# Out-projection of a Mamba block as three passes over split operands, with new call orders and banks

## The edit

The gated tile and the scaled `W_out` are each split into a high part (a copy by ScalarE) and a low part (a subtraction by GpSimd or VectorE), and the out-projection runs as three passes. The lists of all four compute engines and the PSUM banks are put in another order. The buffer for the squares now lies in the place of the staged weights.

```diff
+Y_SPLIT_BY_DVE = ((1, 0), (1, 1))
...
-        sq = [sb(f"sq{c}", DI)[:, :] for c in range(TPS)]
+        y2 = [[sb(f"y{c}_{part}", DI, F32R) for part in ("hi", "lo")] for c in range(TPS)]
+        sq = [stage_io[:, n_wi + c * DI:n_wi + (c + 1) * DI] for c in range(TPS)]
...
+        def act_wo_hi(a, n):
+            a.wait_ge(wo_scaled, 1)
+            cols = slice(n * n_wo // 2, (n + 1) * n_wo // 2)
+            a.activation(WO[0][:, cols], st_wo[:, cols], ACT.Copy).then_inc(wo_split[0], 1)
+
+        def pool_wo_lo(g, n):
+            g.wait_ge(wo_split[0], n + 1)
+            cols = slice(n * n_wo // 2, (n + 1) * n_wo // 2)
+            g.tensor_tensor(WO[1][:, cols], st_wo[:, cols], WO[0][:, cols].bitcast(F32),
+                            ALU.subtract).then_inc(wo_split[1], 1)
+
+        def act_y_hi(a, s, c):
+            a.wait_ge(mx["yg"], s * TPS + c + 1)
+            if s:
+                filled(a, "O", s - 1, c)
+            a.activation(y2[c][0][:, :], yg[c][:, :], ACT.Copy).then_inc(mx["yhi"], 1)
+
+        def y_lo(eng, s, c):
+            eng.wait_ge(mx["yhi"], s * TPS + c + 1)
+            eng.tensor_tensor(y2[c][1][:, :], yg[c][:, :], y2[c][0][:, :].bitcast(F32),
+                              ALU.subtract).then_inc(mx["ylo_dve" if (s, c) in Y_SPLIT_BY_DVE else "ylo"], 1)
...
         def act_square(a, s, c):
...
+            else:
+                a.wait_ge(wo_split[1], 2)
...
         def pe_out(pe, s, c):
...
-            pe.wait_ge(wo_scaled, 1)
-            pe.wait_ge(mx["yg"], s * TPS + c + 1)
-            for q in range(NQ):
-                ins = pe.matmul(dst[:, 0:D], yg[c][:, q * P:(q + 1) * P], st_wo[:, q * D:(q + 1) * D],
-                                start=(q == 0), stop=(q == NQ - 1))
-            ins.then_inc(done, 1)
+            pe.wait_ge(wo_split[1], 2)
+            y_split(pe, s, c)
+            product(pe, dst[:, 0:D], lambda a, k: y2[c][a][:, k * P:(k + 1) * P], lambda a, k: wo2[a][:, k, :],
+                    range(NQ)).then_inc(done, 1)
```

From the lists, the end of the mixer of sequence 1 (TensorE, then VectorE):

```diff
             pe_first(pe, 2, 3)
-            pe_y(pe, 1, 1)
+            pe_second(pe, 2, 1, 0)
+            pe_ms(pe, 1, 0)
+            pe_second(pe, 2, 0, 0)
             pe_out(pe, 1, 0)
-            pe_second(pe, 2, 0, 0)
-            pe_ms(pe, 1, 0)
+            pe_ms(pe, 1, 1)
             pe_out(pe, 1, 1)
-            pe_ms(pe, 1, 1)
-            pe_second(pe, 2, 1, 0)
             pe_second(pe, 2, 0, 2)
-            pe_second(pe, 2, 1, 2)
-            pe_second(pe, 2, 1, 3)
-            pe_second(pe, 2, 0, 3)
-            pe_turn(pe, 5)
             pe_second(pe, 2, 0, 1)
             pe_second(pe, 2, 1, 1)
+            pe_second(pe, 2, 1, 2)
+            pe_turn(pe, 5)
...
             dve_gated(v, 1, 1)
+            y_lo(v, 1, 0)
+            dve_mean_square(v, 1, 0)
+            hidden_lo(v, 2, 1)
+            y_lo(v, 1, 1)
+            dve_mean_square(v, 1, 1)
             hidden_lo(v, 2, 2)
```

More of the change, by code:

```diff
@@ L135, in macaron @@
         WB = [sb(f"wb_{part}", n_wb, F32R) for part in ("hi", "lo")]
+        WO = [sb(f"wo_{part}", n_wo, F32R) for part in ("hi", "lo")]
         WI = [sb(f"wi_{part}", n_wi, F32R) for part in ("hi", "lo")]
@@ L138, in macaron @@
         wb2 = [w[:, :].rearrange("p (k n) -> p k n", k=HT) for w in WB]
+        wo2 = [w[:, :].rearrange("p (k n) -> p k n", k=NQ) for w in WO]
         wi2 = [w[:, :].rearrange("p (m k n) -> p m k n", m=NWT, k=KD) for w in WI]
@@ L244, in macaron @@
             "wo_in", "params_in", "identity_in", "consts_in", "biases_in", "gate_in", "stored"))
-        wa_split, wi_split = ([sem(f"{w}_{part}_done") for part in ("hi", "lo")] for w in ("wa", "wi"))
+        wa_split, wi_split, wo_split = ([sem(f"{w}_{part}_done") for part in ("hi", "lo")] for w in ("wa", "wi", "wo"))
         wb_hi_done, wb_lo_done = sem("wb_hi_done"), [sem(f"wb_lo{e}_done") for e in range(NEXP)]
@@ L914, in dve_gated, with y_split @@
             v.tensor_tensor(y4, y4, gs[s][:, :, c * P:(c + 1) * P], ALU.mult).then_inc(mx["yg"], 1)
+        def act_wo_hi(a, n):
[16 more added lines that the diff above has]
+                              ALU.subtract).then_inc(mx["ylo_dve" if (s, c) in Y_SPLIT_BY_DVE else "ylo"], 1)
+        def y_split(eng, s, c):
+            before = [(s2, c2) for s2 in range(NSEQ) for c2 in range(TPS) if (s2, c2) <= (s, c)]
+            by_dve = len([m for m in before if m in Y_SPLIT_BY_DVE])
+            if (s, c) in Y_SPLIT_BY_DVE:
+                eng.wait_ge(mx["ylo_dve"], by_dve)
+            else:
+                eng.wait_ge(mx["ylo"], len(before) - by_dve)
         def act_square(a, s, c):
@@ L1041, in _ @@
         def _(pe):
-            for n in range(0, 28):
+            for n in range(0, 24):
                 pe_warm(pe, n)
             pe_turn(pe, 0)
-            for n in range(28, 40):
+            for n in range(24, 40):
                 pe_warm(pe, n)
@@ L1052, in _ @@
             pe_first(pe, 0, 3)
-            pe_first(pe, 1, 2)
+            pe_second(pe, 0, 0, 0)
             pe_first(pe, 1, 1)
+            pe_second(pe, 0, 0, 1)
             pe_first(pe, 1, 0)
             pe_second(pe, 0, 1, 0)
-            pe_second(pe, 0, 0, 0)
             pe_second(pe, 0, 1, 1)
-            pe_second(pe, 0, 0, 1)
             pe_second(pe, 0, 0, 2)
@@ L1063, in _ @@
             pe_second(pe, 0, 1, 3)
+            pe_first(pe, 1, 2)
             pe_first(pe, 1, 3)
+            pe_turn(pe, 2)
             pe_second(pe, 1, 0, 0)
-            pe_second(pe, 1, 0, 1)
-            pe_turn(pe, 2)
-            pe_second(pe, 1, 1, 0)
             pe_bcdt(pe, 0)
@@ L1071, in _ @@
             pe_dt(pe, 0)
+            pe_second(pe, 1, 0, 1)
+            pe_second(pe, 1, 0, 2)
+            pe_second(pe, 1, 1, 0)
             pe_second(pe, 1, 1, 1)
-            pe_second(pe, 1, 0, 2)
+            pe_second(pe, 1, 0, 3)
             pe_second(pe, 1, 1, 2)
-            pe_second(pe, 1, 0, 3)
             pe_second(pe, 1, 1, 3)
@@ L1078, in _ @@
             pe_pair(pe, 0, 'G', 0)
+            pe_decay(pe, 0, 1, 1)
             pe_sums(pe, 0)
+            pe_decay(pe, 0, 0, 1)
             pe_decay(pe, 0, 1, 0)
-            pe_decay(pe, 0, 0, 1)
+            pe_bc(pe, 0)
             pe_decay(pe, 0, 0, 0)
-            pe_bc(pe, 0)
             pe_turn(pe, 3)
             pe_pair(pe, 0, 'G', 1)
+            pe_px(pe, 0, 0)
+            pe_px(pe, 0, 1)
             pe_bcdt(pe, 1)
-            pe_px(pe, 0, 1)
-            pe_px(pe, 0, 0)
+            pe_pair(pe, 1, 'X', 0)
             pe_dt(pe, 1)
-            pe_decay(pe, 0, 1, 1)
-            pe_pair(pe, 1, 'X', 1)
-            pe_pair(pe, 1, 'X', 0)
+            pe_state(pe, 0)
             pe_y(pe, 0, 0)
             pe_cpt(pe, 0)
-            pe_state(pe, 0)
+            pe_pair(pe, 1, 'X', 1)
+            pe_y(pe, 0, 1)
+            pe_ms(pe, 0, 0)
+            pe_pair(pe, 1, 'G', 1)
             pe_pair(pe, 1, 'G', 0)
-            pe_y(pe, 0, 1)
-            pe_pair(pe, 1, 'G', 1)
-            pe_ms(pe, 0, 0)
             pe_out(pe, 0, 0)
@@ L1102, in _ @@
             pe_out(pe, 0, 1)
+            pe_px(pe, 1, 1)
+            pe_px(pe, 1, 0)
+            pe_sums(pe, 1)
             pe_bc(pe, 1)
@@ L1105, in _ @@
             pe_decay(pe, 1, 0, 0)
-            pe_sums(pe, 1)
+            pe_turn(pe, 4)
             pe_decay(pe, 1, 0, 1)
             pe_decay(pe, 1, 1, 1)
[L1109 to L1115, removed]
             pe_state(pe, 1)
             pe_cpt(pe, 1)
+            pe_first(pe, 2, 2)
+            pe_first(pe, 2, 1)
+            pe_first(pe, 2, 0)
+            pe_y(pe, 1, 0)
+            pe_y(pe, 1, 1)
             pe_first(pe, 2, 3)
-            pe_y(pe, 1, 1)
+            pe_second(pe, 2, 1, 0)
+            pe_ms(pe, 1, 0)
+            pe_second(pe, 2, 0, 0)
             pe_out(pe, 1, 0)
-            pe_second(pe, 2, 0, 0)
-            pe_ms(pe, 1, 0)
+            pe_ms(pe, 1, 1)
             pe_out(pe, 1, 1)
-            pe_ms(pe, 1, 1)
-            pe_second(pe, 2, 1, 0)
             pe_second(pe, 2, 0, 2)
-            pe_second(pe, 2, 1, 2)
-            pe_second(pe, 2, 1, 3)
-            pe_second(pe, 2, 0, 3)
-            pe_turn(pe, 5)
             pe_second(pe, 2, 0, 1)
             pe_second(pe, 2, 1, 1)
+            pe_second(pe, 2, 1, 2)
+            pe_turn(pe, 5)
+            pe_second(pe, 2, 0, 3)
+            pe_second(pe, 2, 1, 3)
             pe_first(pe, 3, 0)
+            pe_first(pe, 3, 2)
             pe_first(pe, 3, 1)
-            pe_first(pe, 3, 2)
+            pe_second(pe, 3, 0, 0)
             pe_second(pe, 3, 1, 0)
             pe_first(pe, 3, 3)
-            pe_second(pe, 3, 0, 0)
-            pe_second(pe, 3, 0, 1)
             pe_second(pe, 3, 1, 1)
@@ L1142, in _ @@
             pe_second(pe, 3, 0, 2)
+            pe_second(pe, 3, 0, 1)
             pe_second(pe, 3, 0, 3)
@@ L1153, in _ @@
             act_hidden(a, 0, 0)
-            act_hidden_hi(a, 0, 0)
             act_wa_hi(a, 3)
```

(197 more changed lines are left out.)

21 lines of the change are left out of this document (4 added, 17 removed), and 30 rows, old and new, of the table PSUM_FILLS.

## What the kernel has to compute

```python
x = x + 0.5 * ffn(layernorm(x))     # two experts, hard gate; 256 -> 512 -> 256
x = x + mixer(layernorm(x))         # Mamba-2 block, below
x = x + 0.5 * ffn(layernorm(x))     # the same weights again
# mixer, float32 throughout
gate, xBC, dt = split(h @ W_in)
xBC = silu(causal_conv(xBC, taps=4) + conv_b)
y = scan(xBC, softplus(dt + dt_bias), A) + D_skip * x
y = y * silu(gate)                                  # [tokens, 512]
y = y * rsqrt(mean(y * y) + EPS) * norm_w
out = y @ W_out                                     # [512, 256]
```

## Baseline

| | before |
|---|---|
| time, median of 2 runs | 104.15 us (104.02 to 104.28) |
| profiled execution, its own time | 103.7 us |
| its span on the slowest core | 101.9 us |
| TensorE busy, share of the span | 96.6 us, 95% |
| VectorE busy | 76.8 us, 75% |
| ScalarE busy | 65.1 us, 64% |
| GpSimd busy | 38.8 us, 38% |
| granted TensorE clock | 0.999 to 1.0 on all cores |
| chain of waits by engine | PE 73%, DVE 14%, issue 5%, DMA 4% |

### Profiler output for the unedited kernel

One profiled execution on the slowest core, in us unless ns is written; L12 is line 12 of the kernel. 1 busy time (PEld: TensorE's weight loads), 2 busy tenths in 40 slices (PEclk: granted clock), 3 DMA queues, 4 the chain that ended last, 5 costly groups with the idle time before them and its releaser, 6 DMA issues.

```text
span 101.9 us, 2201 instructions; the slowest of 8 cores (101.4 to 101.9 us)
## 1 busy us (share of the span) xinstructions
PE 96.6 (95%) x772; PEld 87.2 (86%) x772; DVE 76.8 (75%) x204; ACT 65.1 (64%) x127; POOL 38.8 (38%) x52
## 2 busy tenths in 40 slices
PE   5969999999999999999999999999999999999990
PEld 4749989999999999799976977899868999999980
DVE  0269699919945999999978899999987386922561
ACT  5024899998994515999479569899675502176500
POOL 6020200099539403987573162496322622000000
PEclk9999999999999999999999999999999999999999
DMA  2499998500000000000000000000000000010013
GB/s 64 104 251 314 319 281 269 219 0 0 6 0 6 0 0 0 0 0 6 0 0 0 6 3 0 0 0 0 3 6 0 0 0 0 6 51 0 0 51 103
DMA packets 3040, 5.28 MB, mean 52 GB/s; under 512 B 467, under 2 KB 1747, under 8 KB 3030
## 3 DMA queue, kind: packets, MB, share of 16 engines
q1 hardware_dynamic: 3030, 5.15, 16.9%
HBM read 4.62 MB, written 0.52 MB: 51 GB/s over the span
## 4 chain that ended last, share of the span: by engine, by line
PE 73%; DVE 14%; issue 5%; DMA 4%; POOL 1%; SPq 0%; DVEq 0%; POOLq 0%
PE bank L266 51%; DVE acc L616 6%; PE bank L893 4%; PE bank L943 4%; PE bank L437 4%; DMA X<-in_x 4%; PE bank L531 2%; PE bank L889 2%; PE bank L820 2%; DVE X L560 1%; PE bank L284 1%; PE bank L783 1%; DVE st L378 1%; DVE xn L425 1%; DVE mv L384 1%
## 5 line engine op out<-in xcount | busy, mean ns | idle before, releaser
L266 PE MATMUL bank<-wb_hi,hid_hi 128*128 128x256 f32 x64 | 18.2, 284 | 0.0
L266 PE MATMUL bank<-wb_lo,hid_hi 128*128 128x256 f32 x64 | 17.9, 280 | 0.0
L266 PE MATMUL bank<-wb_hi,hid_lo 128*128 128x256 f32 x64 | 17.9, 279 | 0.0
L266 PE MATMUL bank<-xt_hi,wa_hi 128*128 128x256 f32 x64 | 16.9, 285 | 0.0
L266 PE MATMUL bank<-xt_hi,wa_lo 128*128 128x256 f32 x64 | 16.5, 280 | 0.0
L499 ACT ACTIVATE hidf<-bank,prm 128x256 f32<-128x256 f32 x32 | 13.2, 470 | 4.0 <-PE bank L266 3.7
L512 DVE TENSOR_TENSOR hid_lo<-hidf,hid_hi 128x512 fp32r<-128x512 f32 x14 | 10.3, 760 | 5.3 <-ACT hid_hi L506 5.3
L616 DVE SCALAR_TENSOR_TENSOR acc<-bank,prm,acc 128x255 f32<-128x255 f32 (+5 forms) x30 | 13.6, 473 | 1.0 <-ACT acc L600 0.8
L266 PE MATMUL bank<-xt_lo,wa_hi 128*128 128x256 f32 x64 | 12.8, 281 | 0.0
L266 PEld LDWEIGHTS bank<-xt_hi,wa_hi 128*128 128x128 f32 x64 | 12.1, 188 | 0.3 <-ACT hidf L499 0.2
L266 PEld LDWEIGHTS bank<-wb_hi,hid_hi 128*128 128x128 f32 x64 | 12.0, 188 | 0.1
(11 more groups left out here) (129 smaller groups left out, 224.1 us busy)
## 6 DMA issues: line engine op xcount, KB each, us to landing
stage_ab<-in_wa SPq DMA_DIRECT2D x4, 256.0 KB, 5.5
stage_ab<-in_wb SPq DMA_DIRECT2D x2, 512.0 KB, 7.1
stage_io<-in_win SPq DMA_DIRECT2D x1, 640.0 KB, 9.8
X<-in_x SPq DMA_DIRECT2D x4, 128.0 KB, 4.4
stage_io<-in_win SPq DMA_DIRECT2D x2, 256.0 KB, 9.8
stage_io<-in_wout SPq DMA_DIRECT2D x1, 512.0 KB, 10.3
out<-X SPq DMA_DIRECT2D x4, 128.0 KB, 1.7
cst<-in_cst SPq DMA_DIRECT2D x1, 192.5 KB, 9.6
```

The costliest lines, as they stand in the source:

```text
L266: ins = pe.matmul(dst, lhs(a, k), rhs(b, k), start=begin and n == 0, stop=end and n == len(passes) - 1)
```

## Measured

New time over old: 1.0058, so slower.

The kernel after takes 104.64 us (median of 26 runs), before 104.06 us (25 runs): the ratio is 1.0058, 95% interval 1.0037 to 1.0079. That is within 2%, but clearly on the slow side. The predicted 102.5 us missed by 2.1 us and the range ended at 104.2 us. Runs in which one die had a lowered clock are left out of the ratio.

The account below looks back on a forecast made before the run. TensorE was taken to bound the kernel over most of its span. 104.15 us, minus 1.8 for the out-projections, minus 0.1 for the reordering, plus 0.3 for a gap, gave 102.5 us, range 101.0 to 104.2.

Parts of the forecast that it names:

- The passes themselves: Out-projection: each call goes from 1.83 and 1.93 us to twelve passes of 0.118 us, 1.42 us; about 1.8 us off four.
- I count nearly all of it: Out-projection: two calls lie where TensorE has hardly any slack, so nearly all of the 1.8 us saving counts.
- The two calls of sequence 1: Out-projections of the second sequence: 0.4 to 0.5 us off each call, counted nearly in full.
- The reordering itself moves no work; I give it 0.1 us of gain: New order of the engines' call lists: moves no work, 0.1 us of gain.
- The waits: After the last projection: four products instead of five cover the final norm and its transposes; gap of some 0.3 us.
- VectorE's two subtractions: Added split work on VectorE: two subtractions at 0.68 us each.
- Table loads: ScalarE: sequence 1's dA stands next to the other exponential, behind all SiLU calls; two table loads of 1.28 us fall away.
- The other side: VectorE full from 60 to 70 us; TensorE waits for split tiles and last transposes, about 1.2 us each: 104.9 us.

## Review

### Why the prediction was wrong

The main cause of the outcome: the reordered call lists cost more than the three-pass product gains, and half of the gain cannot be had because VectorE, not TensorE, sets the pace where it falls. With the new lists and the old float32 product the kernel took 106.23 us, 1.8% (1.1 to 2.4%) above before; with the product split as well it takes 104.64 us. With the split's calls put into the old lists it took 110.62 us, 5.9% above before; a part of this is a lowered clock on five cores, and the three at full clock were 3 us longer.

The steps are judged by the transposes that TensorE does for each norm. Norms 2 and 3 open the mixer of the two sequences, norms 4 and 5 their last feed-forward; sequence 0's out-projections lie between norms 3 and 4, sequence 1's between norms 4 and 5. Single distances are those of core 0.

**The passes themselves: the new price right, the saving too large.** The prediction took a call from some 1.9 us to 1.42 us, 0.45 us off each, 1.8 us for four. The trace after has 48 passes at 0.12 us, 1.4 us a call. But the old call was priced too high, at the time that it holds in the chain of waits: between two kernels that differ by the split alone, TensorE gets from the first of sequence 1's two calls to norm 5's transposes in 6.76 and 6.07 us. That is 0.35 us a call, 1.4 us for four.

**"I count nearly all of it", for the two calls of sequence 0: wrong, 0.9 us of the sum.** The prediction saw that the chain lay on VectorE from 56 to 65 us, and still counted 0.9 us because TensorE was 9.67 us busy of 10. With a quarter of these two calls left out of the kernel before, 0.9 us of TensorE's work, the time was 104.08 against 104.19 us (ratio 0.9993). TensorE's busy time between the transposes of norms 3 and 4 fell by 0.91 us and the stretch stayed at 22.1 us. In the new lists this stretch is 21.35 us with the long and with the short product alike, VectorE busy 20.62 us in both. With sequence 1's conv taps on VectorE cut to half their columns, in the kernel after, the same stretch lost 0.69 us and the time fell to 103.75 us. The taps themselves lost 1.9 us, so VectorE holds this stretch, but a cut of its work does not come through one for one.

**The two calls of sequence 1, counted at 0.9 us: right in kind, a third too large.** In the kernel before TensorE is busy without a gap between norms 4 and 5, so what is saved there counts. With a quarter of these calls left out of the kernel before, the time fell by 0.5 us (ratio 0.9947, 0.9904 to 0.9989), and the way from norm 4's transposes to the end by 0.7 us. Between the new lists with the old and with the split product it is 0.6 us: 0.7 us for the two calls, less 0.1 us lost ahead of them.

**"The reordering itself moves no work; I give it 0.1 us of gain": wrong in sign, and an error as large as that for sequence 0.** From norm 1's transposes to the end of the span the middle of the eight cores takes 87.84 us before and 88.72 us with the new lists and the old product, 0.9 us more, with TensorE's busy time within 0.2 us of the old. On core 0, 0.65 us of it lie behind norm 5's transposes (17.26 us against 16.6), where the same products are left to do. A part of that is a gap: the next product starts 0.75 us behind the transposes' start instead of 0.36, as it waits for VectorE's split of the last hidden tile. At the very end VectorE has two halves and two adds in a row, as two earlier adds stand late in its list, where before it waited for TensorE and had one add left. Moving one split of VectorE and one product of TensorE closed the gap but did not repair the time (104.78 us), as the transposes came 0.3 us later. Which single calls of the lists cost the time was not isolated. The whole kernel was 1.8% longer with these lists, 1.9 us, and its middle core 1.4 us. What goes beyond 0.9 us is not shown to come from the lists: there are three runs, and the start of norm 1, behind the loads, differs by up to 2.6 us between the cores of one execution.

**The waits: about the size forecast, in another place.** The prediction gave 0.3 us for a gap at norm 5's transposes. In the kernel after they start at 84.84 us and the next product at 85.61; with the last hidden split moved ahead of the norm it follows 0.42 us behind instead of 0.77. So the gap is 0.35 us, but TensorE waits for that split and not for the norm, and the gap is there with the old product too, so it is part of what the lists cost. Besides, TensorE waits 0.5 us for sequence 0's second low part and 0.5 us for its sum of squares; both lie in the stretch that VectorE paces. VectorE's two subtractions, put at 0.68 us each from a like one, took 0.95 us.

**Table loads: right in number.** There are seven instead of nine, 2.6 us less for ScalarE. No run took them alone, so what they are worth is open.

**The other side** was drawn as VectorE being full and TensorE waiting for split tiles, 104.9 us. The time is near that, but partly by luck: VectorE being full was half of the mechanism, while TensorE waited only 0.5 us for a split tile, where it does not count, and the cost of the lists was missing. The sum by what was measured from norm 1 on is: 104.1, minus 0.6 for sequence 1, minus 0 for sequence 0, plus 0.9 for the lists, which is 104.4 us. The 0.2 us to the 104.64 us measured lie ahead of norm 1, and their cause is open.

A wrong turn on the way: VectorE instructions stretched by GpSimd looked like the cost of the lists. Moving three calls took 2.1 us off VectorE's busy time and left the time at 104.63 us.

### What to carry to other kernels

Where two engines are both over 90% busy, either can set the pace, and their busy shares do not say which. Cut the work of one of them alone (a quarter of a product, half the columns of a tap) and see whether the distance between two milestones moves, before a saving on it is counted. When a change comes with new call lists, time the lists with the old operation: an operation that needs another order pays for that order too. Busy time that a bad overlap adds is a cost only behind the point where that engine stops waiting for others: here 2.1 us of it, ahead of that point, were worth nothing. Price an instruction by the distance from its start to a later milestone in two kernels, not by the time that a chain of waits gives it: here 0.35 us came off a call and not 0.45.

### What the runs showed of the hardware that was not expected

Some VectorE instructions with all operands in SBUF that begin while GpSimd runs one are held until that one ends: the gate product took 1.53 us instead of 0.41, its end 0.3 us behind GpSimd's, and the 128x2 mask 1.27 us instead of 0.16. The Trainium skill, "SBUF — State Buffer", section "Who interferes with whom", says that a VectorE instruction with two SBUF inputs contends with a GpSimd instruction that reads SBUF, and calls the shared port pair an exclusive lock. By that rule the gate product, begun 0.06 us behind the GpSimd instruction, waits for its end, and the trace agrees. The conv taps, one of whose inputs lies in PSUM, kept their mean of 473 ns in both kernels.

With the split on the old lists, core 3's granted clock went from 1.00 to 0.50 (1.2 GHz) in the course of four microseconds with TensorE busy 2.3 us, while core 2, busy 2.3 us in the same four, kept 1.00. The way from norm 3's to norm 4's transposes took 25.75 us on core 3 and 22.94 us on core 2, so a list that opens gaps of near a microsecond in TensorE can cost more than the gaps.
